# A shared network in 24 tiles between routed expert units, with result sums on GpSimd

## The chip, the cores and the metric

One core of one Trainium2 chip. The metric is the device time of one execution in microseconds (us); a smaller one is better. PE is TensorE, DVE VectorE, ACT ScalarE, POOL GpSimd and SP SyncE.

## The reference

```python
x = x + ga * attention(layernorm(x) * (1 + ca) + sa)
h = layernorm(x) * (1 + cb) + sb
shared = (silu(h @ shared_gate.T) * (h @ shared_up.T)) @ shared_down.T
probs = sigmoid(h @ router_w.T + routing_bias)
w = top-2 of 8 probs, normalised to sum 1
routed = sum over e of w[e] * ((silu(h @ gate_w[e]) * (h @ up_w[e])) @ down_w[e])
x = x + gb * (shared + routed)
```

x is 8 batches of 512 tokens with 128 channels, float32. The attention has 16 heads of 8 channels and binarised weights. The inner width of the shared network and of each expert is 256.

## The kernel before, in words

There is no scheduler: the program of each engine is written out by hand, runs in its written order, and waits on counting semaphores. Attention runs batch by batch up to about 482 us of the profiled execution. Then comes the feed-forward part, which the change touches.

**Routed units.** Every token goes to two of eight experts. GpSimd scatters each batch's records (the normalised token, its weight and its home row) into regions of the DRAM tensor `routed`, one region to an expert: 8 indirect DMAs of 128 rows to a batch (`scatter_rows`, L733). Tables that VectorE works out (`early_tables`, `late_tables`) cut the regions into 43 units: 28 pairs of 256 rows (0 to 27), then 15 single units of 128 rows. The first 16 pairs need batches 0 to 5 alone; unit 16 and later ones need the rows of all 8 batches in DRAM. For unit u:

- SP loads its rows into a ring of 8 slots (`load_unit`, L622). Ahead of unit 16 SP waits until all scatters have landed; ahead of units 13 and 14 it writes padding rows (`pad_regions`, L630).
- PE transposes the rows (`unit_T`, L1752), makes gate and up products (`unit_up`, L1764) and the down product (`unit_dn`, L1778).
- ACT copies the transposed rows (L961), takes silu (L966) and writes y, scaled by the token's weight (L972).
- DVE copies the expert's weights (`unit_weights`, L1358), multiplies silu by up (`unit_act`, L1344) and reads the home rows (L1339); for the last it also waits until the slot's former unit was sent.
- POOL sends y to the DRAM tensor `results`, one indirect DMA to 128 rows (`send_unit`, L794): 71 sends in all.

The PE loop has three units in flight; a step i holds up(i), T(i+2) and dn(i-2), in this order. So a result of ACT and DVE has a step or more until PE asks for it.

**Shared network.** It runs batch by batch: `shared_up` (L1719, four products of 512 columns to a batch), `shared_silu` (ACT, L948), `shared_act` (DVE, L1310) and `shared_dn` (L1729, eight products of 128 columns). Batches 0 and 1 go among the last attention steps, batch 2 ahead of the units, and batches 3 to 7 behind the last unit.

**End.** When all sends have landed, SP loads `results` back, two transfers of 256 KB to a batch (L652). DVE adds the two (`add_results`, L1404), for batches 3 to 7 adds the shared part from PSUM (L1422), multiplies by gb (L1409) and adds to x1 (L1410); SP stores the batch (L655). Of this end PE works on the shared batches while the results come in.

**Batch 7.** Its records are made late: `layer_norm2` (DVE, L1011), `modulate2` (POOL, L719 and L724), then router, ranks and rows (`assign_rows`) inside steps 1 to 6 of the unit loop; POOL issues its eight scatters in one block ahead of send 4. The eight scatters of batch 6 stand in one block ahead of `modulate2`.

Of the kernel before, what the change touches and what calls it, by code (L numbers as in the profile page):

```python
# [5 lines left out]
ALU = mybir.AluOpType  # L6
# [43 lines left out]
FIRST_SHARED = 3  # L50


def adaln_block(nc: bass.Bass, x, Wq, bq, Wk, bk, Wv, bv, Wp, bp, sh_gate, sh_up, sh_down,
                gate_w, up_w, down_w, router_w, routing_bias, c, wmod, out):
    ctx = ExitStack()
    with ctx:
# [63 lines left out]
        router_bias = sb("router_bias", [P, E])  # L120
        shared_w = sb("shared_w", [P, 4, P])
# [162 lines left out]
        results_loaded = [sem(f"results_loaded{i}") for i in range(B)]  # L284
        out_ready = sem("out_ready")
# [95 lines left out]
        def shared_bank(b, j, which):  # L381

            if b < FIRST_SHARED:
                return mx_bank[j][:, which, :]
            turn = (IC * (b - FIRST_SHARED) + j) % 3
            if turn == 0:
                return (pv_bank, misc)[which][:]
            return mx_bank[2 - turn][:, which, :]

        def down_bank(b):  # L390

            return st_bank[(b + 1) % 2]

# [79 lines left out]

        OUT_ORDER = (3, 0, 4, 1, 5, 2, 6, 7)
# [5 lines left out]
        def _(sp):  # L480
# [172 lines left out]
            for place, b in enumerate(OUT_ORDER):  # L653
                sp.wait_ge(out_ready, place + 1)
                sp.dma_start(out_v[:, b], x1[:, TT * b:TT * (b + 1), :]).then_inc(out_stored, 16)  # L655
# [6 lines left out]
        def _(pool):  # L662
# [87 lines left out]
            def scatter(b):  # L750

                hold(pool, rows_ready, b.n + 1)
                for i in range(K_TOP * TT):
# [44 lines left out]
            for u in range(UNITS):  # L798
                if u == 4:
                    scatter(B_LAST)  # L800
                send_unit(u)


        @block.scalar
        def _(act):
# [137 lines left out]
            def shared_silu(b, j):  # L943

                act.wait_ge(s_full, IC * b + j + 1)
                if b > FIRST_SHARED:
                    act.wait_ge(s_act, IC * (b - 1) + j + 1)
# [8 lines left out]
            shared_silu(2, 0)  # L956
            shared_silu(2, 1)
# [19 lines left out]
            for i in range(UNITS + 2):  # L977
                if i < UNITS:
                    unit_silu(i)
                if i + 2 < UNITS:  # L980
                    unit_xT(i + 2)
                if i == UNITS + 1:
                    shared_silu(FIRST_SHARED, 0)
# [6 lines left out]

            shared_silu(FIRST_SHARED, 1)
            for b in range(FIRST_SHARED + 1, B):
                for j in range(IC):
# [844 lines left out]
```

## Time and profile before

| | us |
|---|---|
| median of 3 runs (650.39 to 659.82) | 650.78 |
| the profiled execution | 649.38 |
| its span in the trace | 647.6 |
| PE busy | 604.2 (93%) |
| DVE busy | 505.8 (78%) |
| ACT busy | 406.3 (63%) |
| POOL busy | 258.9 (40%) |

The span is what the trace covers; the execution's own time is 1.8 us longer. Busy time is the sum over an engine's instructions. Times are counted from the span's start. An entry such as `[0.30 <-issue]` says how long the engine was idle ahead of the instruction and what ended the idle time. In the timeline a row can hold several instructions (x8), and PE's durations contain a drain that overlaps the next instruction, so PE's pace is read from one start to the next.

### The profile page before, as it was taken

The page shows a single profiled execution, that of the slowest core. Times are in us where ns is not written, and L with a number is a line of the kernel's source. Part 1 is how long each engine was busy: PE and PEld are TensorE (multiplying, and loading weights), DVE is VectorE, ACT ScalarE, POOL GpSimd, SP SyncE. Part 2 cuts the span into 40 slices and gives each one's busy share as a digit, 9 for nine tenths or more (in the row PEclk, how much of TensorE's full clock was granted, in tenths as well). Part 3 has the DMA queues.
Part 4 walks back from the last instruction along what each step waited for, and adds up shares of the span by engine and source line. Part 5 has one row for each costly group of instructions (what it writes and reads, how often), then busy time and mean ns, then how long its engine had stood idle before and what let it go on. Part 6 is the DMA issues. An engine that isn't in the chain of part 4 may idle for free.

```text
span 647.6 us, 10640 instructions
## 1 busy us (share of the span) xinstructions
PE 604.2 (93%) x3453; PEld 281.7 (43%) x3453; DVE 505.8 (78%) x1064; ACT 406.3 (63%) x790; POOL 258.9 (40%) x309
## 2 busy tenths in 40 slices
PE   4969999999999999999999999999999997998993
PEld 2322333333423333333333333323236896998862
DVE  4659887989888998898899888898847686444578
ACT  2236677687777777777776777767882653555520
POOL 4303032051453436245243523502524577777700
PEclk9769999999999999999999999999999999999998
DMA  3443122222223234222322222210172134322173
GB/s 106 127 86 103 54 78 78 75 74 64 79 85 100 69 94 115 70 75 67 109 76 70 78 67 71 82 54 18 38 219 76 33 107 111 98 76 81 55 267 125
DMA packets 49612, 56.87 MB, mean 88 GB/s; under 512 B 9833, under 2 KB 38795, under 8 KB 49556
## 3 DMA queue, kind: packets, MB, share of 16 engines
q1 hardware_dynamic: 43928, 46.26, 24.8%
q0 software_dynamic: 4320, 8.47, 3.8%
q10 hardware_dynamic: 1308, 1.46, 0.9%
q8 instruction: 28, 0.46, 0.3%
q14 instruction: 28, 0.23, 0.1%
HBM read 38.36 MB, written 17.92 MB: 87 GB/s over the span
## 4 chain that ended last, share of the span: by engine, by line
PE 72%; DVE 13%; ACT 5%; DMA 4%; issue 3%; POOL 1%; SPq 1%; ACTq 0%; DVEq 0%; POOLq 0%
PE pv L1584 15%; PE st L1573 15%; PE mx L1558 14%; PE mx L1764 8%; DVE neg_max L1054 6%; PE st L1778 4%; PE mx L1719 3%; PE misc L1451 3%; PE misc L1478 2%; ACT pt L848 2%; PE st L1729 2%; DMA even_qk<-k_parts 1%; DVE stats_sb L1003 1%; PE pv L1752 1%; PE misc L1484 1%
## 5 line engine op out<-in xcount | busy, mean ns | idle before, releaser
L848 ACT ACTIVATE pt<-st 128x512 f32<-128x512 f32 x496 | 282.2, 598 | 104.1 <-PE st L1573 96.8
L1054 DVE TENSOR_REDUCE neg_max<-mx 128x2 f32<-128x1024 f32 x248 | 294.3, 1215 | 49.2 <-PE mx L1558 46.6
L1584 PE MATMUL pv<-pt,vs 128*32 128x512 f32 x1024 | 136.4, 605 | 0.3 <-ACT pt L848 0.3
L733 POOL DMA_INDIRECT routed<-rec,row_u x64 | 63.7, 996 | 131.8 <-PE pv L1584 115.3
L1573 PE MATMUL st<-even_qk 74*128 74x512 bf16 x256 | 87.6, 383 | 4.2 <-ACT pt L848 2.0
L1573 PE MATMUL st<-qs,ks 74*128 74x512 bf16 x240 | 81.4, 383 | 1.8 <-ACT pt L848 1.1
L794 POOL DMA_INDIRECT results<-qs,home_u x71 | 72.1, 1016 | 27.3 <-issue 20.9
L1558 PE MATMUL mx<-even_qk 72*128 72x512 bf16 x240 | 73.0, 385 | 7.7 <-DMA even_qk<-k_parts 4.1
L1558 PE MATMUL mx<-ks,qs 72*128 72x512 bf16 x256 | 76.5, 380 | 2.8 <-DVE neg_max L1054 2.5
L434 POOL TENSOR_TENSOR qk_r<-qk_f,qk_parts 128x512 f32<-128x512 f32 x15 | 17.4, 1163 | 109.7 <-DVE qk_parts L426 109.5
L1573 PEld LDWEIGHTS st<-even_qk 74*128 74x128 bf16 x256 | 20.6, 98 | 73.2 <-ACT pt L848 53.1
L966 ACT ACTIVATE vs<-mx 128x512 f32<-128x512 f32 (+1 forms) x43 | 22.5, 523 | 42.6 <-PE mx L1764 42.6
L1573 PEld LDWEIGHTS st<-qs,ks 74*128 74x128 bf16 x240 | 18.9, 98 | 67.5 <-ACT pt L848 51.8
L1764 PE MATMUL mx<-vs,pt 128*128 128x256 f32 (+1 forms) x224 | 45.0, 344 | 2.8 <-DVE vs L1344 1.6
L1584 PEld LDWEIGHTS pv<-pt,vs 128*32 128x32 f32 x1024 | 20.1, 108 | 52.9 <-issue 38.1
L1558 PEld LDWEIGHTS mx<-even_qk 72*128 72x128 bf16 x240 | 21.9, 99 | 38.2 <-DVE neg_max L1054 12.0
L1764 PEld LDWEIGHTS mx<-vs,pt 128*128 128x128 f32 x224 | 35.7, 191 | 6.2 <-ACT vs L961 1.9
L1558 PEld LDWEIGHTS mx<-ks,qs 72*128 72x128 bf16 x256 | 23.8, 98 | 31.0 <-DVE neg_max L1054 8.7
L1344 DVE TENSOR_TENSOR vs<-vs,mx 128x512 f32<-128x512 f32 (+1 forms) x29 | 17.1, 590 | 17.2 <-ACT vs L966 17.2
L972 ACT ACTIVATE qs<-st,ks 128x128 f32<-128x128 f32 x71 | 23.1, 365 | 7.4 <-PE st L1778 7.1
L1764 PE MATMUL mx<-vs 128*128 128x256 f32 (+1 forms) x120 | 24.5, 347 | 1.9 <-DVE pt L1344 1.6
L1719 PE MATMUL mx<-h2T,shared_w 128*128 128x512 f32 x48 | 22.2, 595 | 0.0
(212 smaller groups left out, 766.6 us busy)
## 6 DMA issues: line engine op xcount, KB each, us to landing
even_qk<-q_parts SPq DMA_DIRECT2D x48, 96.0 KB
qs<-q_parts SPq DMA_DIRECT2D x48, 96.0 KB
ks<-k_parts SPq DMA_DIRECT2D x48, 96.0 KB
even_qk<-k_parts SPq DMA_DIRECT2D x42, 96.0 KB
ks<-routed SPq DMA_DIRECT2D x28, 130.0 KB, 2.4
q_parts<-qk_parts SPq DMA_DIRECT2D x21, 128.0 KB
k_parts<-qk_parts SPq DMA_DIRECT2D x7, 384.0 KB, 2.3
x_in<-L_attn_x SPq DMA_DIRECT2D x8, 256.0 KB, 3.2
```

Source lines behind the costliest of these rows:

```text
L733: pool.indirect_dma_start(out=routed_dram, out_offset=bass.IndirectOffsetOnAxis(ap=row_u[:, k, t:t + 1], axis=0), in_=rec[b.par][:, k, t, ...
L794: pool.indirect_dma_start(out=result_dram, out_offset=bass.IndirectOffsetOnAxis(ap=home_u[:, slot, h:h + 1], axis=0), in_=y_u[slot][:, h, ...
L848: act.activation(pt[n % 2][:, hh, :], score_bank(b, n, hh), ACT.Exp, scale=SCALE).then_inc(exp_done, 1)
L966: act.activation(silu_u[u % 2][:, 0:halves(u) * I], up_bank(u, 0), ACT.Silu).then_inc(silu_ready, 1)
L972: last = act.activation(y_u[u % RING][:, h, :], y_bank(u)[:, h, :], ACT.Copy, scale=xu[u % RING][:, h, C:C + 1])
L1054: dve.tensor_reduce(neg_max[g % 2][:, hh, 2 * half:2 * half + 2], mx_bank[half][:], AX_X, ALU.max, negate=True).then_inc(mx_free, 1)
L1558: last = pe.matmul(mx_bank[half][:, t, :], qs[b.par][0:PROD, h, q0:q0 + P], ks[b.par][0:PROD, h, :], start=True, stop=True)
L1573: pe.matmul(score_bank(b, n, hh), ks[b.par][0:STACK, h, j * P:(j + 1) * P], qs[b.par][0:STACK, h, :], start=True, stop=True).then_inc(st_f ...
L1584: last = pe.matmul(pv_bank[32 * hh:32 * (hh + 1), :], vs[b.par][:, j, HG * g + hh, :], pt[n % 2][:, hh, :], start=(n % Y_SLOTS == 0), stop ...
L1719: last = pe.matmul(shared_bank(b, j, which), shared_w[:, IC * which + j, :], h2T[:, T * b:T * (b + 1)], start=True, stop=True)
L1764: last = pe.matmul(up_bank(u, m // IC)[:, m % IC * rows:(m % IC + 1) * rows], w_unit[u % WRING][:, m * P:(m + 1) * P], xuT[u % 2][:, 0:row ...
L1778: last = pe.matmul(y_bank(u)[:, h, :], act_u[u % ARING][:, first:first + P], w_unit[u % WRING][:, 2 * I + j * C:2 * I + (j + 1) * C], star ...
```

## The change

- The shared network of batches 2 to 7 is cut into 24 tiles of 128 tokens. Tile q stands in step 16 + q of the unit loop: `tile_up` (four products of 128 columns) right behind `unit_up`, `tile_dn` (two products) right behind `unit_dn`, with `tile_silu` on ACT and `tile_act` and `tile_sum` on DVE. All tiles use the one PSUM bank `misc`. The tile's result is multiplied by gb and added to x1 at once.
- Batch 2's shared part no longer stands ahead of the units, nor batches 3 to 7 behind them. Units 0 to 15 have no tiles.
- `layer_norm2` of batch 7 stands ahead of `shared_sum(1)`; ranks, `assign_rows` and `late_tables` of batch 7 come one step earlier.
- The scatters of batch 6 wait in part for shared silus, and three of them stand behind `modulate2`. Those of batch 7 go two by two ahead of sends 5, 6, 7 and 8.
- The padding writes are spread over units 13 to 16.
- At the end POOL adds the two results of batches 0 to 6; DVE does the rest, in the order of the batches.

```diff
-FIRST_SHARED = 3
+FIRST_SHARED = 2
+TILES = TT * (B - FIRST_SHARED)
+TILE_STEPS = tuple(range(EARLY_PAIRS, EARLY_PAIRS + TILES))
...
             for u in range(UNITS):
-                if u == 13:
-                    pad_regions(range(0, E // 2))
-                if u == 14:
-                    pad_regions(range(E // 2, E))
+                if EARLY_PAIRS - 3 <= u <= EARLY_PAIRS:
+                    first = 2 * (u - EARLY_PAIRS + 3)
+                    pad_regions(range(first, first + 2))
                 if u == EARLY_PAIRS:
                     sp.wait_ge(padding_written, 16 * (E + 1))
                     sp.wait_ge(scattered, BATCH_ROWS * B)
...
-            for b in OUT_ORDER:
+            for b in range(B):
                 for k in range(K_TOP):
                     sp.dma_start(results[b][k], result_v[:, k, b]).then_inc(results_loaded[b], 16)
...
-            scatter(B_LAST.plus(-1))
+            for i in range(IC * FIRST_SHARED):
+                pool.wait_ge(s_silu, i + 1)
+                scatter(B_LAST.plus(-1), range(i, i + 1))
             rstd(mv2, ve2, var2_ready, rstd2, rstd2_ready, stats2_ready, B_LAST)
-            rows_scattered(B_LAST.plus(-1))
+            scatter(B_LAST.plus(-1), range(IC * FIRST_SHARED, IC * FIRST_SHARED + 1))
             modulate2(B_LAST)
+            scatter(B_LAST.plus(-1), range(IC * FIRST_SHARED + 1, K_TOP * TT))
...
             for u in range(UNITS):
-                if u == 4:
-                    scatter(B_LAST)
+                if u == 1:
+                    rows_scattered(B_LAST.plus(-1))
+                if 5 <= u < 5 + TT:
+                    scatter(B_LAST, range(K_TOP * (u - 5), K_TOP * (u - 4)))
                 send_unit(u)
+
+            for b in range(B - 1):
+                pool.wait_ge(results_loaded[b], 16 * K_TOP)
+                pool.tensor_tensor(results[b][0], results[b][0], results[b][1], ALU.add).then_inc(sums_ready, 1)
...
+            def tile_silu(q):
+
+                act.wait_ge(s_full, IC * FIRST_SHARED + q + 1)
+                act.activation(silu_t[q % 2], misc[:, 0:I], ACT.Silu).then_inc(s_silu, 1)
...
                 if i < UNITS:
                     unit_silu(i)
+                if i in TILE_STEPS:
+                    tile_silu(tile_at(i))
                 if i + 2 < UNITS:
                     unit_xT(i + 2)
...
+            def tile_act(q):
+
+                dve.wait_ge(s_silu, IC * FIRST_SHARED + q + 1)
+                dve.tensor_tensor(act_t[q % 2], silu_t[q % 2], misc[:, I:2 * I], ALU.mult).then_inc(s_act, 1)
+
+            def tile_sum(q):
+
+                done = FIRST_SHARED + q
+                row = tile_of(q)
+                dve.wait_ge(s_down, done + 1)
+                dve.wait_ge(s_out, done)
+                dve.tensor_tensor(gated_t, misc[:, 0:C], gb_bc[:, row // TT, :], ALU.mult).then_inc(s_gated, 1)
+                dve.wait_ge(s_gated, done + 1)
+                dve.tensor_tensor(x1[:, row, :], x1[:, row, :], gated_t, ALU.add).then_inc(s_out, 1)
...
-            shared_act(2, 1)
+            layer_norm2(B_LAST)
             shared_sum(1)
-            layer_norm2(B_LAST)
             for u in range(2):
                 unit_rows(u)
-            shared_sum(2)
             for i in range(UNITS):
                 ahead = i + 2
+                if i - 1 in TILE_STEPS:
+                    tile_sum(tile_at(i - 1))
...
                 unit_act(i)
+                if i in TILE_STEPS:
+                    tile_act(tile_at(i))
...
+            def finish(b):
 
                 r, xb = results[b][0], x1[:, TT * b:TT * (b + 1), :]
+                if b < B - 1:
+                    dve.wait_ge(sums_ready, b + 1)
+                else:
+                    dve.wait_ge(results_loaded[b], 16 * K_TOP)
+                    linked(dve.tensor_tensor(r, r, results[b][1], ALU.add))
                 linked(dve.tensor_tensor(r, r, gb_bc[:, b:b + 1, :].to_broadcast([P, TT, C]), ALU.mult))
                 dve.tensor_tensor(xb, xb, r, ALU.add).then_inc(out_ready, 1)
...
+            def tile_up(q):
+
+                if q == 0:
+                    pe.wait_ge(misc_free, use(B_LAST, "rank_last") + 1)
+                else:
+                    pe.wait_ge(s_gated, FIRST_SHARED + q)
+                for m in range(2 * IC):
+                    last = pe.matmul(misc[:, m * P:(m + 1) * P], shared_w[:, m, :], h2T[:, tile_of(q) * P:(tile_of(q) + 1) * P],
+                                     start=True, stop=True)
+                last.then_inc(s_full, 1)
+
+            def tile_dn(q):
+
+                pe.wait_ge(s_act, IC * FIRST_SHARED + q + 1)
+                for j in range(IC):
+                    last = pe.matmul(misc[:, 0:C], act_t[q % 2][:, j * P:(j + 1) * P], shared_down[:, j, :],
+                                     start=(j == 0), stop=(j == IC - 1))
+                last.then_inc(s_down, 1)
...
             for i in range(UNITS + 2):
                 if i < UNITS:
                     unit_up(i)
+                if i in TILE_STEPS:
+                    tile_up(tile_at(i))
                 if i + 2 < UNITS:
                     unit_T(i + 2)
...
                 if i >= 2:
                     unit_dn(i - 2)
+                if i in TILE_STEPS:
+                    tile_dn(tile_at(i))
```

In the following excerpts of the engines' programs a row is one or several instructions of the same form (x4), with line, operation, output and inputs; line numbers are those of each kernel's own file. First PE, step 16 of the unit loop and the start of step 17, before: mx holds up products, pv the transposes, st the down products.

```order
L1764 MATMUL mx<-vs,pt 128x256 x4
L1752 MATMUL pv<-ident,ks 128x128 x2
L1778 MATMUL st<-pt 128x128 x4
L1764 MATMUL mx<-vs,pt 128x256 x4
L1752 MATMUL pv<-ident,ks 128x128 x2
```

The same place after the change:

```order
L1756 MATMUL mx<-vs,pt 128x256 x4
L1781 MATMUL misc<-h2T,shared_w 128x128 x4
L1744 MATMUL pv<-ident,ks 128x128 x2
L1770 MATMUL st<-pt 128x128 x4
L1789 MATMUL misc<-shared_down,qk_f 128x128 x2
L1756 MATMUL mx<-vs,pt 128x256 x4
```

The step has got six products of 128 columns; between a tile's up (L1781) and its down (L1789) stand only the transposes and the down products of one unit. Next POOL, from the records of batch 7 to the end of its program, before: `routed` rows are scatters, `results` rows sends.

```order
L726 COPY rec<-home 128x8
L728 TENSOR_SCALAR home<-home 128x8
L794 DMA results<-qs,home_u 8192x128 x8
L733 DMA routed<-rec,row_u 33920x130 x8
L794 DMA results<-qs,home_u 8192x128 x63
```

And after the change, up to send 5:

```order
L732 COPY rec<-home 128x8
L734 TENSOR_SCALAR home<-home 128x8
L739 DMA routed<-rec,row_u 33920x130 x3
L804 DMA results<-qs,home_u 8192x128 x10
L739 DMA routed<-rec,row_u 33920x130 x2
L804 DMA results<-qs,home_u 8192x128 x2
```

Three scatters of batch 6 have come ahead of send 0; the scatters of batch 7 come in four pairs with a unit's two sends between them, so the last of them stands ahead of send 8 and no longer ahead of send 4. Behind the 71 sends stand seven additions of POOL (L817). Last DVE, near its end before, the rest of batch 2 and batch 6 (qs and ks: the loaded results, st: the shared part, x: x1):

```order
L1409 TENSOR_TENSOR qs<-qs,gb_bc 128x512
L1410 TENSOR_TENSOR x<-x,qs 128x512
L1404 TENSOR_TENSOR ks<-ks 128x512
L1422 TENSOR_TENSOR ks<-st,ks 128x512
L1409 TENSOR_TENSOR ks<-ks,gb_bc 128x512
L1410 TENSOR_TENSOR x<-x,ks 128x512
```

After the change, batches 6 and 7:

```order
L1435 TENSOR_TENSOR ks<-ks,gb_bc 128x512
L1436 TENSOR_TENSOR x<-x,ks 128x512
L1434 TENSOR_TENSOR ks<-ks 128x512
L1435 TENSOR_TENSOR ks<-ks,gb_bc 128x512
L1436 TENSOR_TENSOR x<-x,ks 128x512
```

Of 39 instructions of 128x512 that stood behind the last unit's product (ten of them products of silu and up) 17 are left: a pair for each of batches 0 to 6, and three for batch 7.

## Rows read from the trace of the kernel before

**Rows 1.** Windows: stretch, length, busy PE, PEld, DVE, ACT, POOL, clock, DMA share, GB/s.

```profile
501.40:611.00 109.60, 104.03 (x712) 95.35 (x711) 65.36 (x201) 58.53 (x159) 80.44 (x80) 1.00 0.29 82
546.00:592.00 46.00, 46.00 (x313) 42.47 (x312) 22.08 (x55) 24.75 (x70) 35.64 (x35) 1.00 0.31 87
592.00:600.30 8.30, 6.08 (x51) 5.57 (x49) 3.68 (x11) 3.70 (x13) 6.29 (x7) 1.00 0.29 79
620.00:632.00 12.00, 12.00 (x53) 7.29 (x52) 10.27 (x16) 2.39 (x4) 0.00 (x0) 1.00 1.02 362
```

**Rows 2.** Timeline of PE, a pair unit and a single unit: start, us, what.

```profile
551.09 1.89 PE L1764 MATMUL mx<-vs,pt 128*128 128x256 f32 x8
...
552.82 0.38 PE L1752 MATMUL pv<-ident,ks 128*128 128x128 f32 x2
...
553.93 1.89 PE L1764 MATMUL mx<-vs,pt 128*128 128x256 f32 x8
...
606.24 1.06 PE L1764 MATMUL mx<-vs,pt 128*128 128x128 f32 x8
607.13 0.27 PE L1752 MATMUL pv<-ident,ks 128*128 128x128 f32 x1
...
607.69 1.06 PE L1764 MATMUL mx<-vs,pt 128*128 128x128 f32 x8
```

**Rows 3.** Timeline of PE, POOL, SP, DVE: the tail.

```profile
612.54 0.61 PE L1778 MATMUL st<-vs 128*128 128x128 f32 x4
...
615.82 0.97 POOL L794 DMA_INDIRECT results<-qs,home_u  x1 [0.30 <-issue]
...
618.04 1.75 SPq L652 DMA_DIRECT2D qs<-results  x4
...
621.45 0.69 DVE L1404 TENSOR_TENSOR qs<-qs 128x512 f32<-128x512 f32 x1 [1.80 <-DMA qs<-results]
...
644.49 0.69 DVE L1410 TENSOR_TENSOR x<-x,ks 128x512 f32<-128x512 f32 x1
```

**Rows 4.** Timeline: layer norm 2, unit 0, and POOL beside VectorE.

```profile
500.61 1.11 DVE L1011 TENSOR_SCALAR ln<-x,mv,rstd 128x128 f32<-128x128 f32 x4
...
501.48 1.89 PE L1764 MATMUL mx<-vs 128*128 128x256 f32 x8
...
501.80 1.27 POOL L719 TENSOR_TENSOR ln<-ln,mod_now 128x512 f32<-128x512 f32 x1 [6.97 <-DVE ln L1011]
...
502.50 1.13 DVE L1321 TENSOR_TENSOR x<-x,pt 128x512 f32<-128x512 f32 x1
...
503.15 3.15 POOL L724 TENSOR_TENSOR rec<-ln,mod_now 128x512 f32<-128x512 f32 x2
```

**Rows 5.** Timeline of POOL: a send, batch 7's first scatter, the send behind them.

```profile
518.48 0.97 POOL L794 DMA_INDIRECT results<-qs,home_u  x1 [2.00 <-ACT qs L972]
...
523.81 0.97 POOL L733 DMA_INDIRECT routed<-rec,row_u  x1 [0.30 <-issue]
...
533.92 1.32 POOL L794 DMA_INDIRECT results<-qs,home_u  x1 [0.30 <-ACT qs L972]
```

**Rows 6.** Tile routed, SP's queue: unit loads from issue to landing.

```profile
DMA to landing us min/median/max: 1.7/2.2/2.8
```

**Rows 7.** Timeline of ACT, DVE, PE: hand-offs behind matmuls and behind VectorE.

```profile
607.33 0.38 ACT L966 ACTIVATE vs<-mx 128x256 f32<-128x256 f32 x1 [0.52 <-PE mx L1764]
...
607.75 0.42 DVE L1344 TENSOR_TENSOR vs<-vs,mx 128x256 f32<-128x256 f32 x1 [0.20 <-ACT vs L966]
...
540.69 0.68 DVE L1344 TENSOR_TENSOR pt<-vs,mx 128x512 f32<-128x512 f32 x1
...
541.52 1.96 PE L1764 MATMUL mx<-vs 128*128 128x256 f32 x8 [1.58 <-DVE pt L1344]
...
517.00 0.63 ACT L972 ACTIVATE qs<-st,ks 128x128 f32<-128x128 f32 x2
```

**Rows 8.** Lines of POOL by form: an addition of 128x512 with two inputs.

```profile
L434 POOL TENSOR_TENSOR qk_r<-qk_f,qk_parts 128x512 f32<-128x512 f32 x15 | 17.4, 1163 | 109.7 <-DVE qk_parts L426 109.5
```

More of the change, by code:

```diff
@@ L120, in adaln_block @@
         router_bias = sb("router_bias", [P, E])
+        silu_t = [qk_f[i][:, 0:I] for i in range(2)]
+        act_t = [qk_f[i][:, I:2 * I] for i in range(2)]
+        gated_t = hT[:, 0:C]
         shared_w = sb("shared_w", [P, 4, P])
@@ L381, in shared_bank, with tile_of, tile_at @@
         def shared_bank(b, j, which):
[L383 to L388, printed above, removed]
+            return mx_bank[j][:, which, :]
         def down_bank(b):
             return st_bank[(b + 1) % 2]
+        def tile_of(q):
+            return TT * FIRST_SHARED + q
+        def tile_at(step):
+            return TILE_STEPS.index(step) if step in TILE_STEPS else None
         def fill_of(f):
@@ L649, in _ @@
                 sp.wait_ge(yu_sent[slot], 16 * sends(slot, UNITS))
-            for b in OUT_ORDER:
+            for b in range(B):
                 for k in range(K_TOP):
                     sp.dma_start(results[b][k], result_v[:, k, b]).then_inc(results_loaded[b], 16)
-            for place, b in enumerate(OUT_ORDER):
-                sp.wait_ge(out_ready, place + 1)
+            for b in range(B):
+                sp.wait_ge(out_ready, b + 1)
                 sp.dma_start(out_v[:, b], x1[:, TT * b:TT * (b + 1), :]).then_inc(out_stored, 16)
@@ L748, in scatter_in_slots, with scatter @@
                     scatter_rows(b, i)
-            def scatter(b):
-                hold(pool, rows_ready, b.n + 1)
-                for i in range(K_TOP * TT):
+            def scatter(b, part):
+                if part.start == 0:
+                    hold(pool, rows_ready, b.n + 1)
+                for i in part:
                     scatter_rows(b, i)
@@ L989, in _ @@
                     exp_minus_logits(B_LAST, use(B_LAST, "lg_last"))
-            shared_silu(FIRST_SHARED, 1)
-            for b in range(FIRST_SHARED + 1, B):
-                for j in range(IC):
-                    shared_silu(b, j)
         @block.vector
@@ L1712, in shared_up @@
             def shared_up(b, j):
[L1714 removed]
+                if b >= 1:
                     pe.wait_ge(s_act, IC * (b - 1) + j + 1)
[L1716 to L1717 removed]
                 for which in range(2):
@@ L1802, in _ @@
                     router_logits(use(B_LAST, "lg_last"))
-                if i == 6:
+                if i == 5:
                     ranks(B_LAST, use(B_LAST, "rank_last"))
-            shared_up(FIRST_SHARED, 1)
-            for j in range(IC):
-                shared_up(FIRST_SHARED + 1, j)
-            shared_dn(FIRST_SHARED)
-            for b in range(FIRST_SHARED + 2, B):
-                for j in range(IC):
-                    shared_up(b, j)
-                shared_dn(b - 1)
-            shared_dn(B - 1)
 _INS = ["L0_attn_x", "L0_attn_Wq", "L0_attn_bq", "L0_attn_Wk", "L0_attn_bk", "L0_attn_Wv", "L0_attn_bv",
```

68 lines of the change are left out of this document (9 added, 59 removed).

## The prediction

> **What bounds the kernel now.** I read first the windows of the feed-forward part, then the timeline of each engine in it, and last the chain's end; attention, up to 482 us, is not touched. From the first unit at 501.5 us to 611 us TensorE is busy for 104.0 of 109.6 us [rows 1]. Between 546 and 592 us it has no gap at all. A pair unit takes 553.93 - 551.09 = 2.84 us there, of which 1.73 are the up products and 1.11 the transposes and the down products; a single unit takes 607.69 - 606.24 = 1.45 us, 0.89 and 0.56 [rows 2]. Eight matmul instructions of 128 columns (four products) take the same 0.89, so a product of 128 columns costs 0.22 us. The units are bound by TensorE; the gaps are 5.6 us in all, 2.2 of them from 592 to 600.3 us [rows 1].
>
> Behind the last unit (its down product begins at 612.54 us) the bound changes. GpSimd's last send begins at 615.82, SP can issue the first load of results at 618.04, and VectorE begins at 621.45 and ends at 644.49 + 0.69 = 645.2 us, 2.4 us ahead of the span's end [rows 3]. TensorE is full there as well, 12.0 of 12 us, while the results come in at 362 GB/s [rows 1]. So the five shared batches hide behind the return of the results, and the results behind them: 647.6 - 613.0 = 34.6 us for both. The reader is to keep this in mind, since the change takes TensorE's part out of a stretch where it has company and puts it into one where TensorE is alone at the limit.
>
> I make the sum in times of the profiled execution (span 647.6 us, own time 1.8 us more).
>
> **Front.** Batch 2's products leave TensorE's program ahead of unit 0 and four instructions leave VectorE's ahead of layer norm 2, which began at 500.61 [rows 4]. Four at 0.69 [rows 3] are 2.8 us; TensorE's removed products are worth at most 24 of 128 columns at 0.22, 5.3 us. I take 3.5 us: layer norm 2 ends at 498.2 in place of 501.7, and units, records and router of batch 7 come 3.5 us earlier. By itself that would bring unit 16 from 551.1 to about 544, as the gaps of the stretch before it, 5.6 - 2.2 = 3.4 us, would go too (later padding no longer holds up loads, and sends 4 to 7 no longer wait for eight scatters).
>
> **Scatters.** But unit 16 needs all rows of batch 7 in DRAM. GpSimd issues one indirect DMA after the other: eight scatters from 523.81 to 533.92 are 1.27 us each [rows 5]. After the change three scatters of batch 6 stand ahead of send 0, 3.8 us, which the earlier start pays for. Send 2 cannot start before its y: 518.48 - 3.5 = 515.0. From there 19 more slots stand ahead of the last scatter (sends 2 to 7 are 12, seven scatters): 515.0 + 19 x 1.27 = 539.1. It lands 618.04 - 615.82 = 2.2 us later [rows 3], SP reads the row number and issues (I estimate 1 us, between 0.3 and 1.3), and the load lands in 2.2 us [rows 6]: 544.5. TensorE stands at transpose 16 by about 540 and waits some 4 us. With that transpose, a down product and one more unit (0.22 + 0.89 + 2.84) up 16 begins at 548.5 us. The bounds: 544 if nothing waits, 550 if the slots run at 1.32.
>
> **Tiles, pair steps.** A tile adds six products of 128 columns, 0.89 + 0.45 = 1.34 us, to a step in which TensorE was full; 24 of them are 32 us, where no gap is left to take them. A second cost is the wait in the same step: ACT starts 0.20 us behind the end of an up (607.13 to 607.33), takes 0.38 for 256 columns, VectorE starts 0.04 later and takes 0.42, and TensorE follows 0.15 behind VectorE (541.37 to 541.52) [rows 2, 7]. So 1.19 us pass between tile up and tile down. In a pair step 1.11 us of work lie between: a wait of 0.08, and 4.25 us a step. Twelve of them, less 0.2 for two single transposes, are 50.8: unit 28 begins at 599.3.
>
> **Tiles, single steps.** Only 0.56 us of work lie between, so TensorE waits 0.63: 0.89 + 0.89 + 0.56 + 0.63 + 0.45 = 3.42 us a step. (Steps 28 and 29 have a pair's down product and less wait, and come to the same.) Twelve are 41.0: unit 40 begins at 640.3. The wait may be nothing if the engines overlap their ends better, or a full 1.19 if VectorE's weights come in between. The last three units, without tiles, take 1.45 + 1.34 + 0.89, two down products 0.9, the wait for the last product 0.3 and the last down 0.45: 645.6 us. The one bank `misc` adds no wait: the next tile up needs `tile_sum`'s first instruction, which stands at the head of VectorE's step, with a unit's up (0.89 or 1.73 us) as cover.
>
> **Tail.** Now nothing stands beside it. y takes 0.25 + 0.4, the send starts 0.85 later (517.63 to 518.48) [rows 5, 7], SP issues 2.2 later: 649.3; the first batch's results are there after 621.45 - 618.04 = 3.4 us [rows 3]: 652.7. Then GpSimd adds two results in 1.16 us [rows 8] and VectorE multiplies and adds, 0.69 each. Do the two run side by side? At 501.80 to 503.07 GpSimd multiplied; VectorE's addition of two SBUF tensors began at 502.50 and took 1.13 us in place of 0.69, that is, it ended 0.56 behind GpSimd's end. GpSimd's two additions from 503.15 took 3.15 us in place of 2.5 [rows 4]. They took turns. So GpSimd's seven additions, with one VectorE instruction between two of them, run at 1.16 + 0.69 = 1.85: 652.7 + 1.2 + 6 x 1.85 = 665.0. By then VectorE has done six of its 17; eight of the pairs' and three of batch 7 remain, 11 x 0.69 = 7.6: 672.6. The store takes 2.4 us: **675.0 us**. If they ran side by side the loads would set the pace: 4.19 MB at 362 GB/s, the last there at 649.3 + 3.4 + 10.1 = 662.8, two pairs' rest and three instructions, 666.1, end 668.5.
>
> The Trainium skill ("SBUF — State Buffer", section "Who interferes with whom") states that a VectorE instruction with two SBUF inputs and a GpSimd instruction that reads SBUF exclude each other for the whole instruction, and the later one blocks. It speaks against giving GpSimd the additions: by it they save VectorE nothing in turn, as 7 x 1.16 of GpSimd replace 7 x 0.69 of VectorE on one port. The trace agrees at 502.50 us (1.13 us).
>
> **Sum.** 675.0 + 1.8 = 676.8 us for an execution like the profiled one (649.4); the median of the runs lies 1.4 above it, so **678 us**, 27 us (4.2%) slower. In terms: front and scatters -2.6 (548.5 against 551.1), tiles +32, their waits +7.3 less 2.2 of gaps, batches 3 to 7 and the end -34.6 + 29.4, and -1.7 for the shared product that stood between the last units.
>
> **Rivals.** About 13 us (2%) is what a measurement tells from no change here: under 637.8 is faster, over 663.8 slower.
>
> - *No turns on the port:* GpSimd's additions are hidden behind the loads, end 668.5, so 671.5 us. For it: only one place of the trace shows the turns. Against: it shows them from both sides.
> - *No new waits:* scatters early enough (-4.3) and the tile's hand-off hidden (-7.3): 666.5 us. For it: the loop hides hand-offs everywhere now. Against: tile down stands in the tile's own step.
> - *The clock:* in single steps TensorE idles 0.63 of 3.42 us; were the granted clock to fall to half, 12 x 2.8 = 33 us more, 711 us. Against: from 592 to 600.3 it idled 27% at a clock of 1.00 [rows 1].
> - *On the other side, GpSimd paces the units:* if its queue of sends and scatters were the limit and TensorE's modelled busy time hid room for 32 us, then from 515.0 on 75 slots at 1.27 end at 610, first load at 611.2, and the tail's 25.7 us: 636.9, so 640 us, not slower. For it: GpSimd sends without a pause from 521 to 617. It decides if TensorE's step with a tile takes no more than the 2.55 of two sends. Against: 2.84 us a pair is more than two sends, and the single units run at 1.45 against 1.27.
>
> That the change doesn't do what it says can be left out: the programs' order shows a tile in each of the 24 steps.
>
> **How the numbers follow.** Forecast 0.64 (its own range 672 to 684, from the scatters' bounds and the wait of the single steps); no turns 0.14; no new waits 0.12; clock 0.03; GpSimd paces 0.04; 0.03 for others, mostly slower. The range 665 to 685 leaves out the clock, GpSimd's pace and a tenth of the forecast. Slower by over 2%: 0.64 + 0.14 + 0.12 + 0.03 and the others, less a little of "no new waits", 0.94; within 2% 0.04; faster 0.02.
>
> **What would show it.** In the profile after: up 16 at 548 to 549 us behind a wait of about 4 us for the load of `routed`; steps of 4.25 us, then 3.4 us with a TensorE wait of about 0.6 us for `tile_act`; the last down product at about 645 us; then 29 us to the end with VectorE's multiplications and additions of up to 1.8 us apart while GpSimd adds. A last down product before 630 us, or a tail under 22 us, would make the prediction wrong.

## The result and the profile after

The changed kernel takes 685.61 us (median of 10 runs, 682.36 to 696.87) where the kernel before takes 652.1 on the same chip (10 runs): a ratio of 1.0515 [1.0465, 1.0564]. In a second series, with the experiments below (e0), it was 682.89 against 650.76, 1.0487 [1.0453, 1.052]. Some executions of either kernel were a few per cent longer (up to 696.87 and 662.83 us); the ratios leave the longest out and so differ a little from the quotient of the medians. The forecast was 678, or 1.042: slower, as foretold, but 5 to 8 us slower than foretold, in the first series 0.6 us beyond the range's upper end, in the second inside it. The profiled execution took 688.39 us, span 686.6.

The windows of the changed kernel, cut where the stages change (columns as in [rows 1]):

```profile
500.00:545.00 45.00, 40.27 (x237) 35.13 (x238) 33.49 (x116) 21.86 (x53) 30.09 (x31) 0.96 0.26 73
545.00:560.00 15.00, 12.19 (x58) 10.52 (x57) 5.70 (x13) 4.52 (x12) 11.49 (x12) 0.77 0.35 98
560.00:611.00 51.00, 51.00 (x362) 48.33 (x361) 27.07 (x71) 22.43 (x61) 26.44 (x25) 1.00 0.19 55
611.00:652.00 41.00, 37.04 (x307) 34.90 (x307) 25.01 (x72) 16.16 (x50) 15.37 (x15) 1.00 0.14 42
...
660.00:687.00 27.00, 0.00 (x0) 0.00 (x0) 17.12 (x17) 0.00 (x0) 11.70 (x8) 0.51 0.64 233
```

TensorE is now full in the pair units with tiles (51 of 51 us) and nearly so in the single ones (37 of 41). In the last 27 us it does nothing; before, it was busy 12 of 12 us in the middle of its tail [rows 1]. Between 545 and 560 us its granted clock is 0.77 on the average.

The timeline at the two places ahead of unit 16 where TensorE waits, with layer norm 2 (DVE) and GpSimd's send 2 and last scatter (POOL), and then one pair step and two single steps (start, duration, what, and the idle time before it):

```profile
500.33 1.10 DVE L1023 TENSOR_SCALAR ln<-x,mv,rstd 128x128 f32<-128x128 f32 x4
...
500.04 1.97 PE L1756 MATMUL mx<-vs 128*128 128x256 f32 x8 [0.53 <-ACT vs L978]
...
504.61 0.63 PE L1447 MATMUL misc<-ident,rec 128*128 128x128 f32 x4 [0.44 <-POOL rec L730]
506.85 3.43 PE L1756 MATMUL mx<-vs,pt 128*128 128x256 f32 x8 [1.61 <-DVE vs L1368]
...
521.10 0.98 POOL L804 DMA_INDIRECT results<-qs,home_u  x1 [1.97 <-ACT qs L989]
...
546.43 0.96 POOL L739 DMA_INDIRECT routed<-rec,row_u  x1 [0.30 <-issue]
...
552.29 0.69 PE L1744 MATMUL pv<-ident,ks 128*128 128x128 f32 x2 [2.81 <-DMA ks<-routed]
552.77 1.92 PE L1770 MATMUL st<-vs 128*128 128x128 f32 x8
554.48 3.62 PE L1756 MATMUL mx<-vs,pt 128*128 128x256 f32 x8
...
559.25 1.89 PE L1756 MATMUL mx<-vs,pt 128*128 128x256 f32 x8
560.98 1.05 PE L1781 MATMUL misc<-h2T,shared_w 128*128 128x128 f32 x8
561.87 0.38 PE L1744 MATMUL pv<-ident,ks 128*128 128x128 f32 x2
562.09 1.06 PE L1770 MATMUL st<-pt 128*128 128x128 f32 x8
562.99 0.69 PE L1789 MATMUL misc<-shared_down,qk_f 128*128 128x128 f32 x4
...
624.33 1.06 PE L1756 MATMUL mx<-vs,pt 128*128 128x128 f32 x8
...
627.21 0.71 PE L1789 MATMUL misc<-shared_down,qk_f 128*128 128x128 f32 x4 [0.37 <-DVE qk_f L1345]
627.75 1.06 PE L1756 MATMUL mx<-vs,pt 128*128 128x128 f32 x8
...
656.58 0.68 PE L1770 MATMUL st<-vs 128*128 128x128 f32 x4
```

The up products of a pair, 1.89 us in [rows 2], take 3.43 and 3.62 behind the waits of 1.61 and 2.81 us: TensorE runs at the lower of its two levels there (1.2 in place of 2.4 GHz; the granted clock is 0.54 from 506.90 to 510.20 us and 0.50 from 553.00 to 558.30). Before, the same up(2) followed without a gap:

```profile
505.91 1.97 PE L1764 MATMUL mx<-vs,pt 128*128 128x256 f32 x8
```

The step of unit 16 with its tile is a row of starts without a gap. A single step takes 627.75 - 624.33 = 3.42 us, with a wait for `tile_act` ahead of the tile's down product; the bracket shows 0.37 since the end of the product before it is modelled.

The tail: the last send, the first load, GpSimd's sums, VectorE's part.

```profile
659.87 0.98 POOL L804 DMA_INDIRECT results<-qs,home_u  x1 [0.30 <-issue]
...
662.08 3.66 SPq L658 DMA_DIRECT2D qs<-results  x8
...
669.28 3.32 POOL L817 TENSOR_TENSOR qs<-qs 128x512 f32<-128x512 f32 x2 [0.62 <-DMA qs<-results]
672.57 5.04 POOL L817 TENSOR_TENSOR ks<-ks 128x512 f32<-128x512 f32 x3
...
671.41 1.75 DVE L1435 TENSOR_TENSOR qs<-qs,gb_bc 128x512 f32<-128x512 f32 x1
673.19 1.63 DVE L1436 TENSOR_TENSOR x<-x,qs 128x512 f32<-128x512 f32 x1
...
678.09 0.68 DVE L1435 TENSOR_TENSOR ks<-ks,gb_bc 128x512 f32<-128x512 f32 x1
...
683.51 0.69 DVE L1436 TENSOR_TENSOR x<-x,ks 128x512 f32<-128x512 f32 x1
```

While GpSimd adds, VectorE's instructions are recorded at 1.63 to 1.75 us; once it has ended (677.6 us) they take 0.69 as in [rows 3].

One difference lies ahead of all that was changed. Attention ended 3.26 us later in this execution than in the one before: the last strip of y leaves ScalarE at 486.44 us, here and before:

```profile
486.44 0.60 ACT L870 ACTIVATE y_strips<-pv 128x512 f32<-128x512 f32 x1 [1.19 <-PE pv L1580]
```

```profile
483.18 0.60 ACT L854 ACTIVATE y_strips<-pv 128x512 f32<-128x512 f32 x1 [1.19 <-PE pv L1584]
```

The steps of attention are untouched, and the delay is there at the first batch's strip (83.85 against 80.58 us) and doesn't grow. The granted clock from 40 to 60 us was 0.67 in this execution and 0.94 before, and from 0.50 to 0.83 in the experiments' profiles. Below, "aligned" times have these 3.26 us taken off, so that the two profiles can be laid side by side from the end of attention on.

Whether it is this execution's chance or the change's doing is open, and the profiles speak rather against chance. Of the three kernels with the old order (before, e7 and e10 below) e7 ends attention last; of the ten with the change's order e3 ends it first:

```profile
483.60 0.60 ACT L853 ACTIVATE y_strips<-pv 128x512 f32<-128x512 f32 x1 [1.19 <-PE pv L1583]
```

```profile
483.79 0.60 ACT L872 ACTIVATE y_strips<-pv 128x512 f32<-128x512 f32 x1 [1.19 <-PE pv L1582]
```

The three lie at 482.27 to 483.60 us, the ten at 483.79 to 489.77, with 485.4 in their middle: if the change does this, some 2 us of its loss lie here and not in the feed-forward part.

### The profile page after: what moved, and what is told of

It reads as the page before. It is cut to its first block, busy times and chain, and to the rows that moved or that the text cites. A ratio compares the mean times of both kernels' runs of the same rounds, so it can differ in the third digit from the quotient of the medians.

```text
span 686.6 us, 10984 instructions
## 1 busy us (share of the span) xinstructions
PE 618.2 (90%) x3597; PEld 301.8 (44%) x3597; DVE 522.0 (76%) x1110; ACT 408.4 (59%) x802; POOL 271.3 (40%) x316
## 3 DMA queue, kind: packets, MB, share of 16 engines
q1 hardware_dynamic: 43928, 46.26, 23.2%
## 4 chain that ended last, share of the span: by engine, by line
PE 67%; DVE 14%; ACT 6%; DMA 4%; issue 4%; POOL 2%; SPq 1%; DVEq 0%; ACTq 0%; POOLq 0%
PE pv L1580 15%; PE st L1569 14%; PE mx L1554 14%; PE mx L1756 7%; DVE neg_max L1066 6%; PE misc L1781 3%; PE st L1770 3%; PE misc L1447 2%; PE misc L1474 2%; PE misc L1789 2%; ACT pt L864 2%; DVE x L1436 1%; PE misc L1480 1%; DMA even_qk<-k_parts 1%; DVE ln L1023 1%
## 5 line engine op out<-in xcount | busy, mean ns | idle before, releaser
L1569 PE MATMUL st<-even_qk 74*128 74x512 bf16 x256 | 89.0, 389 | 3.1 <-DMA even_qk<-m_rows 1.2
L1554 PE MATMUL mx<-even_qk 72*128 72x512 bf16 x240 | 75.0, 394 | 6.9 <-DVE neg_max L1066 3.6
L1756 PE MATMUL mx<-vs,pt 128*128 128x256 f32 (+1 forms) x224 | 48.1, 361 | 1.8 <-DVE vs L1368 1.6
L1756 PEld LDWEIGHTS mx<-vs,pt 128*128 128x128 f32 x224 | 37.7, 200 | 5.7 <-issue 1.8
L1554 PEld LDWEIGHTS mx<-even_qk 72*128 72x128 bf16 x240 | 22.4, 100 | 38.8 <-DVE neg_max L1066 12.2
L1756 PE MATMUL mx<-vs 128*128 128x256 f32 (+1 forms) x120 | 24.5, 347 | 2.0 <-DVE pt L1368 0.7
L1781 PE MATMUL misc<-h2T,shared_w 128*128 128x128 f32 x192 | 25.3, 275 | 0.0
```

Source lines behind the costliest of these rows:

```text
L1554: last = pe.matmul(mx_bank[half][:, t, :], qs[b.par][0:PROD, h, q0:q0 + P], ks[b.par][0:PROD, h, :], start=True, stop=True)
L1569: pe.matmul(score_bank(b, n, hh), ks[b.par][0:STACK, h, j * P:(j + 1) * P], qs[b.par][0:STACK, h, :], start=True, stop=True).then_inc(st_f ...
L1756: last = pe.matmul(up_bank(u, m // IC)[:, m % IC * rows:(m % IC + 1) * rows], w_unit[u % WRING][:, m * P:(m + 1) * P], xuT[u % 2][:, 0:row ...
L1781: last = pe.matmul(misc[:, m * P:(m + 1) * P], shared_w[:, m, :], h2T[:, tile_of(q) * P:(tile_of(q) + 1) * P], start=True, stop=True)
```

## The experiments

The theory behind them: most of the loss is TensorE's own time for the tiles, put into steps that it already filled; some 8 us are hand-offs in the single steps, some 4 us the late scatters and what TensorE loses around them; what the old place of this work cost was small. A hand-off is the time in which TensorE waits for ScalarE and VectorE to turn one product's result into the next one's input. The rivals are named in each expectation. Differences in us are those of the ratios, times 651.

**e1, the scatters in one block.** All of batch 7's scatters ahead of unit 4's send, as before the change.

```diff
-                if 5 <= u < 5 + TT:
-                    scatter(B_LAST, range(K_TOP * (u - 5), K_TOP * (u - 4)))
+                if u == 4:
+                    scatter(B_LAST, range(K_TOP * TT))
```

> The eight scatters of batch 7 stand in one block ahead of send 4 again, as in the kernel before; all else is the changed kernel. Theory (the spread scatters make unit 16 wait for its rows, and TensorE then works at half clock for two products): the last scatter is issued some 12 us earlier, the wait of about 3 us at transpose 16 and the half-clock stretch behind it go, unit 16 comes 4 to 6 us earlier, 679 to 682 us against 685.6. Rival (unit 16 waits for padding rows or tables): no change, 685 to 686 us.

680.67 us, 1.0473 [1.0431, 1.0514]. The timeline of e1, up(2) and send 2, then the ups of units 15 and 16:

```profile
506.22 1.96 PE L1756 MATMUL mx<-vs,pt 128*128 128x256 f32 x8 [1.62 <-DVE vs L1368]
...
518.78 0.98 POOL L804 DMA_INDIRECT results<-qs,home_u  x1 [1.97 <-ACT qs L989]
...
548.38 1.89 PE L1756 MATMUL mx<-vs,pt 128*128 128x256 f32 x8
...
551.22 1.89 PE L1756 MATMUL mx<-vs,pt 128*128 128x256 f32 x8
```

The wait at transpose 16 is gone, 551.22 - 548.38 is the 2.84 us of [rows 2]. By time alone the gain isn't separated from the changed kernel (the intervals overlap); in e6 below the wait is gone again, and by time e6 and e3 overlap too.

**e2, VectorE adds all.** GpSimd's seven additions go back to VectorE.

```diff
-            for b in range(B - 1):
-                pool.wait_ge(results_loaded[b], 16 * K_TOP)
-                pool.tensor_tensor(results[b][0], results[b][0], results[b][1], ALU.add).then_inc(sums_ready, 1)
...
-                if b < B - 1:
-                    dve.wait_ge(sums_ready, b + 1)
-                else:
-                    dve.wait_ge(results_loaded[b], 16 * K_TOP)
-                    linked(dve.tensor_tensor(r, r, results[b][1], ALU.add))
+                dve.wait_ge(results_loaded[b], 16 * K_TOP)
+                linked(dve.tensor_tensor(r, r, results[b][1], ALU.add))
```

> VectorE adds all pairs of results itself, GpSimd adds none; all else is the changed kernel. Theory (GpSimd and VectorE take turns on one port): VectorE's 24 instructions of 0.69 us in a row take 16.5 us in place of 18.7 from the first addition to the last, 682 to 683.5 us against 685.6. Rival (GpSimd's additions lie beside VectorE's work): seven more instructions on VectorE cost 4.8 us, 690 us.

683.23 us, 1.0507 [1.0462, 1.0553]: no difference that the time shows. The first load of e2, and the first and last of VectorE's 24 instructions:

```profile
657.76 3.65 SPq L657 DMA_DIRECT2D qs<-results  x8
...
661.13 0.69 DVE L1426 TENSOR_TENSOR qs<-qs 128x512 f32<-128x512 f32 x1 [8.99 <-DMA qs<-results]
...
677.86 0.69 DVE L1428 TENSOR_TENSOR x<-x,ks 128x512 f32<-128x512 f32 x1
```

Every one takes 0.69 us, and from first load to the span's end (681.0) it is 23.2 us, against 24.5 with GpSimd's help (662.08 to 686.6). With seven instructions more on VectorE the end came no later: GpSimd's additions had saved nothing.

**e3, the tile's down product one step later.** It goes into another bank (free columns of `pv_bank`), the copy of a unit's transposed rows goes ahead of the tile's silu on ScalarE, and the waits follow.

```diff
-                if i in TILE_STEPS:
-                    tile_dn(tile_at(i))
+                if i - 1 in TILE_STEPS:
+                    tile_dn(tile_at(i - 1))
...
+                pe.wait_ge(xuT_ready, min(TILE_STEPS[q] + 4, UNITS))
...
-                    last = pe.matmul(misc[:, 0:C], act_t[q % 2][:, j * P:(j + 1) * P], shared_down[:, j, :],
+                    last = pe.matmul(tile_bank, act_t[q % 2][:, j * P:(j + 1) * P], shared_down[:, j, :],
```

> The down product of a tile stands one step later, behind the next unit's down product, and writes to spare columns of the bank of the transposes; ScalarE takes the transposed rows ahead of the tile's silu. Theory (in the single steps TensorE waits 0.6 us for the tile's own hand-off through ScalarE and VectorE): the twelve single steps run at 2.8 to 2.9 us in place of 3.43, 6 to 7 us less, 679 to 680 us. Rival (another limit lies close behind, VectorE's weights or the spare columns' bank): a step stays above 3.2 us, 683 us or more.

678.58 us, 1.0427 [1.0379, 1.0476], some 4 to 6 us less than the changed kernel. Single steps of e3:

```profile
612.22 1.06 PE L1760 MATMUL mx<-vs 128*128 128x128 f32 x8
...
614.74 0.68 PE L1794 MATMUL pv<-shared_down,qk_f 128*128 128x128 f32 x4
615.26 1.06 PE L1760 MATMUL mx<-vs,pt 128*128 128x128 f32 x8
```

3.04 us a step instead of 3.42. The expectation's 2.8 to 2.9 was missed: some 0.2 us of waiting is left.

**e4, no tiles.** They go from TensorE, and their steps from ScalarE and VectorE; the rest of the change stays. The output lacks the shared part of batches 2 to 7.

```diff
-                if i in TILE_STEPS:
-                    tile_up(tile_at(i))
...
-                if i in TILE_STEPS:
-                    tile_dn(tile_at(i))
```

> The tiles are left out wholly, so the shared network's part of batches 2 to 7 is missing from the output. Theory (TensorE is full in the steps, so each tile costs its products and its wait): 24 x 1.34 + 7 = 39 us less on TensorE, of which GpSimd's sends (75 slots at 1.3 us from about 518) give a little back: 645 to 651 us. Rival (the units are paced by GpSimd and the tiles lie mostly in gaps of TensorE): less than 15 us, 670 us or more.

647.03 us, 0.9949 [0.9921, 0.9977]. The tiles and their hand-offs are worth 35 us (1.0487 - 0.9949). That it is 3.3 us faster than the kernel before doesn't make the rest of the change good, as that kernel still does the work that is missing here; e10 below is the one to compare it with.

**e8, the tiles on TensorE alone.** The tiles' steps on ScalarE and VectorE go, and the waits on them (the output lacks the same part as e4's):

```diff
-                pe.wait_ge(s_act, IC * FIRST_SHARED + q + 1)
                 for j in range(IC):
                     last = pe.matmul(misc[:, 0:C], act_t[q % 2][:, j * P:(j + 1) * P], shared_down[:, j, :],
```

> The changed kernel with the tiles' products on TensorE alone: the silu, the product and the two sums of each tile are left out and with them the waits on them (the output lacks the shared part of batches 2 to 7). It separates TensorE's own time for the tiles from the hand-offs. Theory (most of the loss is TensorE's own time in steps that it already filled): a tile costs its two rows, 0.89 and 0.45 us from start to next start, in every step, single steps of 2.79 us and pair steps of 4.19, 8 us below the changed kernel at 683 us, so 673 to 677 us, and some 27 us above the kernel without tiles at 647. Rival (the loss is the chain through ScalarE and VectorE, which also slows the units' own silu, copies and products): without the chain it falls to 660 us or less.

675.51 us, 1.0363 [1.03, 1.0426]. Its single steps:

```profile
613.63 1.06 PE L1750 MATMUL mx<-vs 128*128 128x128 f32 x8
614.53 1.06 PE L1773 MATMUL misc<-h2T,shared_w 128*128 128x128 f32 x8
...
615.98 0.61 PE L1780 MATMUL misc<-shared_down,qk_f 128*128 128x128 f32 x4
616.42 1.06 PE L1750 MATMUL mx<-vs,pt 128*128 128x128 f32 x8
```

2.79 us, to the hundredth what the rows of before add up to, 0.89 + 0.89 + 0.56 + 0.45. So 27 us of the 35 are TensorE's own (the intervals leave some 4 us either way), and 8 the hand-offs. In the traces, up(16) to the last down product is 31.1 us longer than in e4 (554.45 to 643.58 against 559.17 to 617.18), near the forecast's 32. In e4 GpSimd's sends lag behind the faster units: from the last down product to the first load it is 7.1 us there and 5.5 in e8, so 1.6 of the 31.1 come back.

**e10, the old place without this work.** The kernel before, with the shared network of batches 3 to 7 left out of its tail on TensorE, ScalarE (not in the cut) and VectorE, and out of its output.

```diff
-            shared_up(FIRST_SHARED, 1)
-            for j in range(IC):
-                shared_up(FIRST_SHARED + 1, j)
-            shared_dn(FIRST_SHARED)
...
-            finish(3)
...
+            for b in (3, 0, 4, 1, 5, 2, 6, 7):
+                finish_first(b)
```

> The kernel before with the shared network of batches 3 to 7 left out of its tail (the output lacks their shared part): what this work cost where it stood. On TensorE it is five batches of 3.44 and 1.78 us, 26 us. Theory (it lay beside the last sends, the loads of the results and the sums, which set the end): only the few us that VectorE's part adds between the first load and the end go, 29.6 us here against 24.9 in the kernel without tiles, so 643 to 649 us where before takes 651. Rival (TensorE's 26 us were on the path to the end): 625 to 630 us.

644.73 us, 0.9894 [0.986, 0.9929]. Where it stood, this work cost 6.9 us (the interval leaves some 2 us either way). The profile of e10, first the window of its tail, then the first load and the first and last of VectorE's rows:

```profile
618.00:640.00 22.00, 0.00 (x0) 0.00 (x0) 15.97 (x24) 0.00 (x0) 0.00 (x0) 0.50 0.80 286
```

```profile
617.31 1.75 SPq L652 DMA_DIRECT2D qs<-results  x4
...
620.77 0.69 DVE L1398 TENSOR_TENSOR qs<-qs 128x512 f32<-128x512 f32 x1 [10.52 <-DMA qs<-results]
...
636.60 0.69 DVE L1404 TENSOR_TENSOR x<-x,ks 128x512 f32<-128x512 f32 x1
```

From the first load to the span's end it is 639.7 - 617.3 = 22.4 us, against 647.6 - 618.0 = 29.6 before [rows 3]. VectorE has 15 instructions fewer (ten products, five sums) and does the other 24 without a gap. Four of the ten products stood ahead of the first addition; the other eleven account for the difference: from the first addition to the start of the last it is 636.60 - 620.77 = 15.8 us here and 644.49 - 621.45 = 23.0 before [rows 3], 7.2 us less. TensorE's 26 us in that tail were hidden; what showed was VectorE's part.

**e0, e5, e9: the wait at transpose 16.** e0 is the changed kernel once more. e5 and e9 put products of 512 columns, which nobody reads, ahead of transpose 16 (seven and three), so that TensorE works through the wait.

```diff
+                if i == EARLY_PAIRS - 2:
+                    pe.wait_ge(misc_free, use(B_LAST, "rank_last") + 1)
+                    for _ in range(FILL):
+                        pe.matmul(misc[:], shared_w[:, 0, :], h2T[:, 0:T], start=True, stop=True)
```

> The changed kernel itself, on the chip of the next three, so that they are read against it. Both theories: a ratio to the kernel before of 1.047 to 1.056 (about 681 to 686 us where before takes 650). In its profile single steps of 3.42 to 3.43 us and pair steps of 4.26; whether the granted clock falls to 0.50 behind transpose 16's wait is open, as one run on record shows the fall (with a wait of 2.81 us) and another does not (with a wait of 2.37 us).

> The changed kernel, with seven products of 128 x 512 columns into a bank that nobody reads at that time (about 3.0 us of TensorE) ahead of transpose 16, so that TensorE works while the loaded rows of unit 16 are still on their way. Theory (the half clock behind that wait is what made up(16) late beyond the late load): the granted clock stays 1.00 from 545 to 560 us, the down product and up(15) behind the wait take 0.95 and 1.8 us where the changed kernel showed 1.92 and 3.62, and up(16) begins some 2.5 us earlier in an execution in which the other would have fallen: 1 to 2.5 us faster than the changed kernel. Rival (the fall was that execution's own and costs the median nothing): the fill takes the wait's place and nothing more, the time is within 1 us of the changed kernel, or up to 1 us above it where the fill is longer than the wait.

> As the kernel with seven filling products, with three: the seven took 6.17 us and not the 3.0 that they were meant to, so that they hid the question. Three of them are 2.65 us, about the wait at transpose 16 (2.3 to 2.8 us). Theory (the half clock behind that wait costs where it falls): the clock stays 1.00 from 545 to 562 us, up(16) begins 4.0 us behind transpose 16 as in the execution without the fall (4.0), not 7.0 as in the one with it; the median is 0 to 2.5 us below the changed kernel, 680.5 to 683, by how many executions fall otherwise. Rival (the fill lengthens the wait, or the clock falls all the same): 683 to 685 us.

e0: 682.89 us, 1.0487 [1.0453, 1.052]; e5: 686.93, 1.0531 [1.0474, 1.0587]; e9: 683.16, 1.0463 [1.0411, 1.0516]. In e0's profile the wait at transpose 16 was there and the clock did not fall behind it (its first row is up(0)):

```profile
498.26 1.97 PE L1756 MATMUL mx<-vs 128*128 128x256 f32 x8 [0.54 <-ACT vs L978]
...
550.03 0.44 PE L1744 MATMUL pv<-ident,ks 128*128 128x128 f32 x2 [2.30 <-DMA ks<-routed]
550.30 1.06 PE L1770 MATMUL st<-vs 128*128 128x128 f32 x8
551.20 1.89 PE L1756 MATMUL mx<-vs,pt 128*128 128x256 f32 x8
...
554.04 1.89 PE L1756 MATMUL mx<-vs,pt 128*128 128x256 f32 x8
```

From transpose 16 to up(16) it is 4.01 us here, 6.96 in the profile above. e5's filling was too long (6.17 us: 0.88 for 512 columns, as 0.22 for 128 would have told me), so its 2.9 us above e0, which neither theory nor rival foresaw, tell nothing of the clock. e9's fits, the clock stays at 1.00, up(16) begins 4.01 us behind the transpose (550.46 to 554.47), and the time can't be told from e0's. The fall costs 3.0 us in the profile above, and 1.7 in those of e4 and e8 (5.67 and 5.68 us for the same stretch); that filling cures it, and is worth it, is not shown.

**e6, e1 and e3 together.**

> The two edits that gave something, together: batch 7's eight scatters in one block ahead of unit 4's send, and each tile's down product one step later with the next unit's copy ahead of the tile's silu. Theory (two separate costs: the late scatters some 3 us, the hand-offs in the steps some 6 us; the rest, some 24 us, is TensorE's own work on the tiles in steps in which it is full): they add up, 8 to 9 us below the changed kernel, 674 to 677 us where before takes 650, no wait at transpose 16, single steps of 3.0 us, and still 3.5 to 4.5% slower than before. Rival (one cost seen twice, what one edit frees the other's wait takes again): no better than the better of the two, 678 to 680 us.

675.56 us, 1.0371 [1.0337, 1.0405]. It is 7.6 us below the changed kernel (e0), without a wait at transpose 16 and with steps of 3.04 us. That agrees with the theory that the two edits add up; by time it isn't separated from e3 alone. TensorE is as full as before (46 of 46 us, as in [rows 1]):

```profile
546.00:592.00 46.00, 46.00 (x326) 43.43 (x325) 26.50 (x64) 21.43 (x57) 29.98 (x30) 1.00 0.25 72
```

Mended, the change is still 3.7% slower.

**e7, the kernel before with the spread padding and the earlier ranks.**

```diff
-                if u == 13:
-                    pad_regions(range(0, E // 2))
-                if u == 14:
-                    pad_regions(range(E // 2, E))
+                if EARLY_PAIRS - 3 <= u <= EARLY_PAIRS:
+                    first = 2 * (u - EARLY_PAIRS + 3)
+                    pad_regions(range(first, first + 2))
...
-                if i == 6:
+                if i == 5:
```

> The kernel before, its shared network where it was, with two small parts of the change alone: the tables' padding spread over units 13 to 16 instead of 13 and 14, and the ranks, the row numbers and the late tables one unit earlier. Theory (the loss is the place of the tiles and the spread scatters; these parts cost nothing): within 2 us of the kernel before, and up to 2 us faster if they shorten the wait for unit 16's rows. Rival (some of the loss is theirs, as the ranks come into a step with more to do): 2 to 6 us slower than before.

649.83 us, 0.998 [0.9956, 1.0003]: the same as before. It is not these parts, and they don't help either.

## Why the prediction was right or wrong

The whole, in differences of ratios: the tiles' products on TensorE +27.0 us (e8 less e4), their hand-offs +8.1 (e0 less e8), the rest of the change +3.6 (e4 less e10), and what the old tail no longer carries -6.9 (e10). That they add up to e0's +31.7 proves nothing, since each is the difference of two neighbours in one row of kernels. The +3.6 is the weakest (some 3 us either way): it holds late scatters and the end, less batch 2's products, which e10 still has ahead of the units and e4 has nowhere, and it may hold the late attention.

- *What bounds the kernel.* Right: units bound by TensorE (e8), the old place of the shared batches nearly free (e10). I wrote that they hide behind the return of the results. TensorE's part did; VectorE's part did not, and that is the 6.9 us (7.2 in the traces).
- *Front.* Half right. Layer norm 2 ends at 501.43, aligned 498.17 as against 498.2. But batch 2's products, which I only took out, had also covered three hand-offs: TensorE now waits 0.53, 0.44 and 1.61 us, where before it had no gap, and up(2) behind the last of these takes 3.43 us. Up(0) came 4.7 us earlier than before (aligned 496.8 against 501.5), up(2) only 2.3 (503.6 against 505.9). Send 2 begins at 521.10, aligned 517.8 instead of 515.0. The half clock is 1.7 us of this: from up(2)'s start to send 2 it is 14.25 us here and 12.56 in e1, whose up(2) took 1.96 behind the same wait.
- *Scatters: the step that failed.* "Up 16 begins at 548.5", bounds 544 to 550. It begins at 559.25, aligned 556.0. So the sum's first term, front and scatters, was -2.6 us in the forecast and is +4.9 here, which is nearly all that this profile is late beyond its late attention. Send 2 was 2.8 us late, the 19 slots took 1.33 us each and not 1.27 (521.10 to 546.43, +1.2), and the half clock behind the wait added 3.0: 7.0 of the 7.5 us. The rest is 0.5 in the landing, row number and load (5.9 us from the last scatter to transpose 16, of which I had estimated 5.4; in e0 it is 5.4). In e0, without the second fall, up(16) begins 55.8 us behind up(0) (554.04 - 498.26) and not 59.2, and is 4.1 us late, 2.8 and 1.2; its median, 682.9, lies within the range. The mechanism (a wait of some us for batch 7's rows) was right, its size was not: I took send 2 to come as much earlier as layer norm 2, took the slots at 1.27 us, priced a wait at its length and left out what TensorE does behind it. The gaps that I took to go did not go either: TensorE still waits 0.93, 0.73 and 0.75 us at 522.11, 540.85 and 544.68 us; the wait for the rows hid this. The clock rival looked for the fall in the single steps, where it does not come (1.00 from 611 to 652 us).
- *Pair steps.* Right: 559.25 to 610.38, 51.1 us, against 50.8.
- *Single steps.* Right: 41.4 us (610.38 to 651.74) against 41.0. The wait of 0.63 is confirmed as a wait by e8 (3.42 - 2.79) and as curable by e3.
- *Tail.* Right in kind, and in its sum by luck: 29.6 us from the last down product's end (656.58 and the 0.45 of its two products: 657.0), against 29.4. The last send starts 2.8 us behind that end, where I had 1.5; [rows 3] show the same 2.8 before (612.54 to 615.82, less 0.45). GpSimd's three additions in a row take 5.04 us, 1.68 each where I had turns of 1.85, and from the first load to the end it is 24.5 us instead of 25.7. The two misses cancel. The engines do take turns: VectorE's instructions are recorded at 1.63 to 1.75 us beside GpSimd's additions and at 0.69 alone, and e2 shows that GpSimd's part saved VectorE nothing. So the rival without turns falls. The Trainium skill ("SBUF — State Buffer", section "Who interferes with whom") states that of two such instructions the one that issues first has the shared ports for its whole length and the other blocks; the trace agrees with these 1.63 to 1.75 us.
- *GpSimd paces the units.* Falls: a step with a tile takes 4.26 us (559.25 to 563.51) and 3.42, not the 2.55 of two sends, and the tiles' products alone cost 27 us (e8 less e4).
- *No new waits.* Falls. With the wait at transpose 16 gone and the hand-offs in the single steps cut to 0.25 us, e6 takes 675.6 us and not 666.5; the waits at the front are still in it.
- The remaining difference of the profiled execution is its late attention, 3.26 us, which the forecast did not have.

What stays open: how often each execution falls to the lower clock, and so how much of the median (rather than of one profile) the two falls make up (e0 and the profile above both have the first; the second alone makes 3 us between them); whether the change delays attention; and what the moved scatters of batch 6 and the new place of layer norm 2 are worth, which no run has alone.

## What to carry to other kernels

Before moving work out of a tail "to fill idle time", ask for each engine whether it is alone at its limit in the new place: 26 us of products cost 6.9 us beside the returning results and VectorE's sums, and 32 us of them cost 27 (31 in the traces) among units that filled TensorE. When an instruction that stood in front of a wait is taken away, its duration is not the gain: look for the hand-offs it covered. And price a wait of TensorE from both sides: by its length, and by its length with what follows it at half the clock.

## Not expected of the hardware

- Behind the same wait the clock falls in one execution and not in the next. Behind up(2)'s wait of 1.60 to 1.62 us the pair's products took 3.43 to 3.62 us in six profiles (the changed kernel, e0, e3, e5, e6, e9) and 1.96 to 1.97 in four (e1, e2, e4, e8). Behind transpose 16's wait of 2.30 to 2.81 us they were slower in three (the changed kernel, e4, e8: 3.62, 2.93, 3.14) and not in three (e0, e2, e3: 1.89). Three units ahead of unit 16, behind a wait for VectorE (before: 1.58 us, at 541.52; e10: 2.54, at 541.19), they took 1.96 us before and 3.75 in e10. From one such profile neither case may be taken as the rule.
